# Hybrid layer on eight cores: products with C in a ring of their own, one double product with B in eight on VectorE, and a rebuilt beginning

## The chip, the cores and the metric

One Trainium2 chip; the program runs on 8 cores, each with one element of the batch (4096 positions of 1024 channels). No core talks to another. The metric is the device time of the slowest core in microseconds.

## The reference, cut to what matters

```python
x = x + attn_a(layernorm(x))      # x_proj = x @ B_w.T; h = A*h + x_proj; y = h @ C_w.T + x * D
x = x + ffn(layernorm(x))         # w -> clip(round(w / mean|w|), -1, 1) * mean|w|;  x @ w.T
x = x + attn_b(layernorm(x))      # the heavy one, below
x = x + ffn(layernorm(x))

# attn_b: D_INNER = 2048, 16 states, DT_RANK = 64
xz = x @ W_in;  x_branch, z_branch = split(xz)
x_conv = silu(causal_conv4(x_branch) + conv_b)
dt_low, Bm, Cm = split(x_conv @ W_x)
dt = sigmoid(dt_low @ W_dt + b_dt) * 0.099 + 0.001
for t:  h = exp(dt_t * A) * h + (dt_t * x_t) * B_t       # per channel and state
        y_t = sum over the 16 states of h * C_t
out = ((y + x_conv * D) * silu(z_branch)) @ W_out
```

## The kernel before, in words

Time is cut into 8 chunks of 512 positions. The 2048 inner channels are 16 tiles of 128 partitions, taken two by two as 8 pairs (p), and each pair goes through 16 states (n). So there are 8 x 8 x 16 = 1024 scan steps. A step, for a pair and a state, is:

- `e` (ScalarE, line 877): the decay exp(dt * A) of each of the two tiles, into one of three banks of `ps_dec`. It waits for the scan three decays earlier.
- `u0` (VectorE, line 1066) and `u1` (GpSimd, line 922): once for two steps, dt * x times the rows of B of both states, 128x1024. `u0` serves the pair's first tile, whose dt * x lies in the PSUM bank `ps_v`; `u1` the second, whose dt * x lies in SBUF (`V1`, in `s_ring`). Eight such batches (m) make a pair.
- `s` (VectorE, line 1075): two scans of 512 columns, into the pair H(s) of `s_ring`, a ring of six pairs.
- `cc` (ScalarE, line 882): the last column of both is kept as the carry for the next chunk.
- `z` (GpSimd, line 930): the product with C, in place in H(s). It waits for the scans and, in all chunks but the last, for `cc`.
- `zs` (TensorE, line 749): adds the product to `ps_y` with an identity matrix in f32. A scan waits for the `zs` six steps back, which frees its place.

The rows of B (`bB`) and C (`bC`) are broadcast from memory by the SP queue. After the 16 states `yg` (VectorE, line 1091) gates the pair, and `dx` (ScalarE, line 869) puts x * D into `ps_y` for the next.

Between these steps, in the same queues, runs all the rest (called tile work here) for the next chunk and for the outputs of the last: the norms, their transposes (`tp`, `te`), the feed-forward products (`fm`, `fr`), the first attention (`xp`, `xs`, `ya`, `ra`), the input projection and convolution (`ix`, `xb`, `cv`, `ct`, `xc`), `xd`, the output projection (`oa`, `ob`, `or`) and the gate (`zm`, `zt`, `g`). A norm is `sm`/`nm`/`sq`/`ve` on ScalarE and VectorE, then `rs`, a power on GpSimd (line 911), then `nb`, `app` on ScalarE (lines 780 and 787).

The order is fixed when the program is built. `order()` writes one list of stages, and each engine takes its own stages of it in that order. A step has two slots of 2 us. `Plan` holds assumed loads of TensorE, ScalarE and VectorE in each slot and puts tile work where it fits; `rs` is put one slot after `ve`, `nb` two slots after `ve` or later. In `order()` the sum `zs` of step i-2 comes at the end of step i, behind the tile work of that step, and `cc` of step i-1 before the decay of step i+1.

Before the first scan all weights are converted: 12 rounds of load (`wl`, 2 MB), cast on GpSimd (`wc`, line 907) and store (`ws`, 1 MB), two staging places in `s_ring`. Chunk 0's input projection loads its weights back from what the rounds stored. VectorE makes the 64 diagonals of the convolution (line 945), splits the bias in three parts (`cbx`, lines 978 to 990) and makes the ternary feed-forward weights (`tsum` line 973, `tern` lines 993 to 1005).

## Time and profile before

| | |
|---|---|
| median of 3 runs | 4258.34 us (4251.72, 4258.34, 4434.76) |
| profiled execution, its own time | 4252.47 us |
| its span on the slowest core | 4250.9 us (the cores: 4198.1 to 4250.9) |
| busy: GpSimd (POOL), VectorE (DVE), TensorE (PE), ScalarE (ACT) | 86%, 84%, 81%, 60% |
| 16 DMA engines | 71% of their time, 791 MB |

How to read it: the busy share is an average over the whole span, and the engines take turns in being the one that the others wait for. So the profile is cut into stretches: the beginning, the scan steps, the tail, and then one chunk at the starts of its pairs. A row of such a cut gives, after the stretch, its length, the busy us of PE, PEld (weight loads), DVE, ACT and POOL with their instructions in brackets, the granted TensorE clock as a share of full speed (2.4 GHz), the DMA share and GB/s. A row of a group of instructions gives line, engine, operation, tiles, shapes and count, then busy us, mean ns of one, and the idle time of the engine just before them with what ended it. A row of a timeline gives start, duration, instruction and, in brackets, the idle time before it.

### The profile page before, as it was taken

To read this page: it belongs to the slowest core of one execution; us is meant where nothing else is said; L and a number is where in the kernel's file an instruction comes from. 1 tells how busy PE (TensorE), PEld (TensorE's weight loads), DVE (VectorE), ACT (ScalarE), POOL (GpSimd) and SP (SyncE) were. 2 spreads that over 40 slices of the span, in tenths; PEclk is the share of its full clock that TensorE was granted. 3 is DMA by queue.
4 is the path that set the end of the run, shared out by engine and by line. 5 is a ranking of instruction groups with operands and counts; after the bars stand their busy time and mean duration, and the time that the engine had idled before them with its cause. 6 is when DMAs were issued, how large, how long until landed. Compare 5 with 4: busy or idle time off the path is not lost.

```text
span 4250.9 us, 60228 instructions; the slowest of 8 cores (4198.1 to 4250.9 us)
## 1 busy us (share of the span) xinstructions
PE 3427.5 (81%) x11140; PEld 1439.2 (34%) x11140; DVE 3562.5 (84%) x3767; ACT 2529.6 (60%) x4899; POOL 3645.2 (86%) x1617
## 2 busy tenths in 40 slices
PE   1557887878988889888988789887898889886767
PEld 1223332333333333333333333333333333332223
DVE  5128898988999889888988889988899889999993
ACT  2337665567656765567655676567655776564552
POOL 0239999989999989988999889998999889999993
PEclk9779999999999999999999999998999899999999
DMA  3785877767667576865777687776866778778773
GB/s 104 243 264 165 215 186 176 188 183 201 187 180 214 165 202 180 184 195 168 205 177 193 170 195 190 179 207 160 213 184 189 195 171 209 184 195 188 161 178 103
DMA packets 328645, 791.48 MB, mean 186 GB/s; under 512 B 37011, under 2 KB 56723, under 8 KB 321299
## 3 DMA queue, kind: packets, MB, share of 16 engines
q1 hardware_dynamic: 328278, 787.63, 70.9%
q14 instruction: 264, 2.16, 0.2%
q8 instruction: 103, 1.69, 0.2%
HBM read 736.64 MB, written 50.86 MB: 185 GB/s over the span
## 4 chain that ended last, share of the span: by engine, by line
PE 39%; DVE 15%; issue 15%; DMA 12%; POOL 10%; ACT 7%; DVEq 1%; SPq 1%; ACTq 0%; POOLq 0%
PE ps_y L749 19%; DVE s_ring L1075 9%; DMA s_ring<-bcr 6%; POOL s_ring L930 5%; POOL s_ring L922 4%; ACT ps_dec L877 3%; DVE s_ring L1066 2%; PE ps_b L712 2%; PE ps_a L712 2%; PE ps_a L703 2%; PE ps_b L703 2%; PE ps_b L694 2%; PE ps_a L694 1%; DMA s_w<-wlin_t 1%; PE ps_a L741 1%
## 5 line engine op out<-in xcount | busy, mean ns | idle before, releaser
L930 POOL TENSOR_TENSOR s_ring<-s_ring 128x1024 f32<-128x1024 f32 x1024 | 2400.6, 2360 | 291.8 <-ACT s_Hcar L882 198.2
L749 PE MATMUL ps_y<-s_ring,s_ident 128*128 128x512 f32 x4096 | 2072.6, 639 | 327.5 <-POOL s_ring L930 269.3
L1075 DVE TENSOR_TENSOR_SCAN s_ring<-ps_dec,s_Hcar,s_ring 128x512 f32<-128x512 f32 x1792 | 2212.9, 1268 | 136.7 <-ACT ps_dec L877 88.3
L877 ACT ACTIVATE ps_dec<-s_dt,s_Aneg 128x512 f32<-128x512 f32 x2048 | 1393.7, 686 | 338.2 <-DVE s_ring L1075 335.4
L749 PEld LDWEIGHTS ps_y<-s_ring,s_ident 128*128 128x128 f32 x4096 | 794.2, 203 | 1245.9 <-issue 1192.4
L922 POOL TENSOR_TENSOR s_ring<-s_ring 128x1024 f32<-128x1024 f32 x512 | 1208.9, 2361 | 7.2 <-DMA s_ring<-bcr 7.2
L1066 DVE TENSOR_TENSOR s_ring<-ps_v,s_ring 128x1024 f32<-128x1024 f32 x512 | 613.4, 1198 | 6.8 <-DMA s_ring<-bcr 6.8
L882 ACT COPY s_Hcar<-s_ring 128x2 f32<-128x2 f32 x896 | 168.8, 188 | 401.1 <-DVE s_ring L1075 400.2
L1075 DVE TENSOR_TENSOR_SCAN s_ring<-ps_dec,s_ring 128x512 f32<-128x512 f32 x256 | 301.4, 1209 | 20.7 <-POOL s_ring L922 10.9
L1091 DVE SCALAR_TENSOR_TENSOR s_yg<-s_zg,ps_y 128x512 bf16<-128x512 f32 x128 | 82.0, 682 | 117.3 <-PE ps_y L749 117.1
L907 POOL CAST s_yg<-s_ring 128x4096 bf16<-128x4096 f32 x12 | 43.2, 3600 | 147.8 <-DMA s_ring<-Win 109.6
L664 PE MATMUL ps_a<-s_identb,s_xln 128*128 128x128 bf16 x512 | 51.0, 259 | 132.0 <-ACT s_xln L787 121.9
L741 PE MATMUL ps_a<-s_xm,s_winz 128*128 128x512 bf16 x504 | 125.6, 394 | 38.7 <-DMA s_winz<-win_t 29.2
L741 PE MATMUL ps_b<-s_xm,s_winz 128*128 128x512 bf16 x520 | 129.0, 393 | 27.5 <-DMA s_winz<-win_t 20.0
L712 PE MATMUL ps_b<-s_xm,s_winx 128*128 128x512 bf16 x504 | 126.8, 397 | 17.5 <-DMA s_winx<-win_t 11.8
L694 PE MATMUL ps_b<-s_w,s_xm 128*128 128x512 bf16 x520 | 126.3, 387 | 12.6 <-ACT s_xm L796 6.6
L703 PE MATMUL ps_a<-s_w,s_yg 128*128 128x512 bf16 x528 | 125.8, 384 | 11.0 <-DMA s_w<-wlin_t 11.0
L860 ACT COPY ps_dec<-s_dt 128x512 f32<-128x512 f32 x128 | 75.3, 588 | 98.5 <-DVE s_ring L1075 98.3
L712 PE MATMUL ps_a<-s_xm,s_winx 128*128 128x512 bf16 x520 | 126.8, 388 | 8.2 <-DMA s_winx<-win_t 5.7
L694 PE MATMUL ps_a<-s_w,s_xm 128*128 128x512 bf16 x504 | 121.8, 385 | 11.6 <-ACT s_xm L796 5.8
L1046 DVE SCALAR_TENSOR_TENSOR s_xc<-s_xc,ps_b 128x512 f32<-128x512 f32 x65 | 43.8, 673 | 103.3 <-ACT s_xc L834 103.1
L869 ACT ACTIVATE ps_y<-s_xc,s_Db 128x512 f32<-128x512 f32 x128 | 87.2, 681 | 70.7 <-DVE s_yg L1091 70.5
(154 smaller groups left out, 2896.1 us busy)
## 6 DMA issues: line engine op xcount, KB each, us to landing
s_ring<-bcr SPq DMA_DIRECT2D x512, 512.0 KB, 5.0
s_ring<-bcr SPq DMA_DIRECT2D x1024, 256.0 KB, 5.8
s_w<-wlin_t SPq DMA_DIRECT2D x48, 1024.0 KB, 8.1
s_winx<-win_t SPq DMA_DIRECT2D x128, 256.0 KB, 5.3
s_winz<-win_t SPq DMA_DIRECT2D x128, 256.0 KB, 6.2
s_x<-x SPq DMA_DIRECT2D x32, 512.0 KB, 4.6
s_ring<-Win SPq DMA_DIRECT2D x8, 2048.0 KB, 12.4
park<-s_x SPq DMA_DIRECT2D x32, 512.0 KB, 5.0
```

Of the source, the lines that this page charges most:

```text
L694: last = pe.matmul(ps[:, :], x_t(c)[:, TC * i + 128 * b:TC * i + 128 * (b + 1)], tile(s_w[h], i), start=(i == 0), stop=(i == KD - 1))
L703: last = pe.matmul(ps[:, :], YG(c, KD * e + i)[:, 128 * b:128 * (b + 1)], tile(s_w[e], i), start=(e == 0 and i == 0), stop=(e == 1 and i = ...
L712: last = pe.matmul(ps[:, :], s_wx[j % 2][:, 128 * i:128 * (i + 1)], tile(x_t(c), i), start=(i == 0), stop=(i == KD - 1))
L741: last = pe.matmul(ps[:, :], s_wz[jj][:, 128 * i:128 * (i + 1)], tile(x_t(c), i), start=(i == 0), stop=(i == KD - 1))
L749: last = pe.matmul(tile(ps_y, jj), s_ident[:, :], H(step_no(c, p, n))[:, jj, :], start=False, stop=(n == NST - 1), skip_group_check=True)
L869: act.activation(tile(ps_y, jj), XC(c, j), AF.Identity, scale=s_Db[:, j:j + 1]).then_inc(sem[k], 1)
L877: act.activation(DEC(*st), tile(s_dt[p % 2], jj), AF.Exp, scale=s_Aneg[:, a:a + 1]).then_inc(sem[k], 1)
L882: act.copy(s_Hcar[:, a:a + 2], H(step_no(c, p, n))[:, :, TC - 1]).then_inc(sem[k], 1)
L922: pool.tensor_tensor(UU(q, 1), both(V1), BB(q), ALU.mult).then_inc(sem[k], 1)
L930: pool.tensor_tensor(H(s), H(s), both(CB(s)), ALU.mult).then_inc(sem[k], 1)
L1066: v.tensor_mul(UU(q, 0), both(ps_v[:, :]), BB(q)).then_inc(sem[k], 1)
L1075: v.tensor_tensor_scan(H(s)[:, jj, :], DEC(*("e", c, p, n, jj)), U(s, jj), s_Hcar[:, a:a + 1] if c else 0.0, ALU.mult, ALU.add).then_inc(s ...
```

## The change

- **Own ring for the products.** H becomes a ring of three pairs, and `z` writes into a second ring Z of three pairs. `z` no longer waits for `cc`, but for `zs` three steps back; a scan waits for `z` and `cc` three steps back. `zs` reads Z.
- **`ux`.** In the batch m = 5 of each pair (`ON_DVE`) the second tile's double product runs on VectorE, between the two scans of a step, instead of `u1` on GpSimd. Its inputs V1 and B both lie in SBUF.
- **Order within a step.** `zs` of step i-2 comes at the beginning of step i, ahead of its tile work; `cc` comes behind the decay and the first scan; `yg` and `dx` come up to half a step earlier. The planner's assumed loads are shifted to match.
- **Norms.** `nb` is put five slots after `ve` or later (`NORM_WAIT`) instead of two; `rs` stays where it is.
- **Beginning.** x is loaded first; the small tables are loaded by ScalarE's queue; the casts of three small weights and the 64 diagonals are made on GpSimd ahead of all its stages; the bias is split as 128x16 and enters the convolution through a 96-row matmul (`s_cb3`, `s_pick`); the feed-forward weights are staged in `s_xc`; there are three staging places for the rounds; chunk 0's projection reads the cast weights in SBUF (no `wx` in chunk 0); five PSUM banks instead of two serve tile work before the first scan; rounds 3 to 11 are placed along the projections; `tsum` comes before the first attention's scan and `tern` after its residual adds.

```diff
+NORM_WAIT = 5
+ON_DVE = 5
-            self.load["PE"][s] = {5: 0.0, 7: 3.9}.get(s % 32, 1.95 if s % 2 else 0.0)
+            self.load["PE"][s] = {4: 0.0, 6: 3.9}.get(s % 32, 0.0 if s % 2 else 1.95)
@@ place_norm
             plan.put(s + 1, ("rs", c, w, b // 2))
+            s += NORM_WAIT
             for k in (b - 1, b):
-                t = max([s + 2] + [t + 1 for t in tp[:max(0, k - 1)]])
+                t = max([s] + [t + 1 for t in tp[:max(0, k - 1)]])
@@ place_front
+    if c == 0:
+        plan.put(s - 3, ("tsum",), ("tmm",))
+        plan.put(ra[-1] + 2, ("tern",), ("yb",))
+        plan.put(ra[-1] + 4, ("wk", 4), ("wk", 5))
@@ place_heavy
-        plan.put(ix[-2] + 1, ("wx", c, j))
+        if c:
+            plan.put(ix[-2] + 1, ("wx", c, j))
+        if c == 0 and j in (3, 7, 11):
+            place_round(plan, 3 + j // 4, ix[-1] + 1)
+            if j == 11:
+                for i in range(6, 12):
+                    place_round(plan, i, ix[-1] + 1 + 4 * (i - 5))
+def place_round(plan, i, t):
+    plan.put(t, ("wc", i))
+    plan.put(t + 2, ("ws", i))
+    if i + 3 < 12:
+        plan.put(t + 2, ("wl", i + 3))
 def place_weights(plan):
-    for i in range(12):
-        plan.put(28 + 6 * i, ("wl", i), ("wc", i))
-        plan.put(36 + 6 * i, ("ws", i))
+    plan.put(1, ("wf", 0), ("wf", 1), ("wl", 0), ("wl", 1))
+    plan.put(6, ("cbt",), ("cbx",))
+    plan.put(10, ("dgs", 0), ("dgs", 1), ("wl", 2))
+    for i in range(3):
+        place_round(plan, i, 20 + 2 * i)
@@ order, the steps
             yield ("bC",) + steps[i + 1]
+        if n == 3:
+            yield ("zs",) + steps[i - 3]
+        if n != 2 and i >= 2:
+            yield ("zs",) + steps[i - 2]
         if i:
             yield ("z",) + steps[i - 1]
-        if even and q + 1 < len(batches):
+        if even and q + 1 < len(batches) and batches[q + 1][2] != ON_DVE:
             yield ("u1",) + batches[q + 1]
         for jj in range(2):
-            if jj == 0 and i and steps[i - 1][0] + 1 < nch:
-                yield ("cc",) + steps[i - 1]
...
             yield ("s", c, p, n, jj)
             if jj == 0 and not even and q + 1 < len(batches):
                 yield ("u0",) + batches[q + 1]
+            if jj == 0 and even and q + 1 < len(batches) and batches[q + 1][2] == ON_DVE:
+                yield ("ux",) + batches[q + 1]
+            if jj == 0 and i and steps[i - 1][0] + 1 < nch:
+                yield ("cc",) + steps[i - 1]
...
             yield from tl.get(slot + jj, ())
-            if jj == 1 and n == 3:
-                yield ("zs",) + steps[i - 3]
-            if jj == 1 and n != 2 and i >= 2:
-                yield ("zs",) + steps[i - 2]
@@ build_nc
-    H = lambda s: pair(s_ring, s % 6)
+    H = lambda s: pair(s_ring, s % 3)
+    Z = lambda s: pair(s_ring, 3 + s % 3)
-    stage_of = lambda i: s_ring[:, 4096 * (i % 2):4096 * (i % 2 + 1)]
+    stage_of = lambda i: s_ring[:, 4096 * (i % 3):4096 * (i % 3 + 1)]
@@ TensorE, ix
-                        pe.wait_ge(*after("wx", c, j))
+                        pe.wait_ge(*(after("wx", c, j) if c else after("wc", j // 4)))
+                        wx = s_wx[j % 2] if c else cast_of(j // 4)[:, 1024 * (j % 4):1024 * (j % 4 + 1)]
@@ GpSimd, ahead of its stages
+                pool.wait_ge(stg, 48)
+                pool.tensor_copy(s_wa[:, :], s_dt[0][:, :]).then_inc(cast, 1)
+                pool.tensor_copy(s_ca[:, :], s_dt[1][:, :]).then_inc(cast, 1)
+                pool.tensor_copy(s_wdt[:, :], stage_dt).then_inc(cast, 1)
+                pool.wait_ge(ready, 8)
+                for j in range(NJ):
+                    for i in range(4):
+                        pool.tensor_single_scalar(diag_of(j // 8)[...], s_ident[:, :], s_cw[...], ALU.mult).then_inc(dgb, 1)
@@ GpSimd, z
                         pool.wait_ge(*after("s", c, p, n, 1))
-                        if c + 1 < NCH:
-                            pool.wait_ge(*after("cc", c, p, n))
-                        pool.tensor_tensor(H(s), H(s), both(CB(s)), ALU.mult).then_inc(sem[k], 1)
+                        if s >= 3:
+                            pool.wait_ge(*after("zs", *step(s - 3)))
+                        pool.tensor_tensor(Z(s), H(s), both(CB(s)), ALU.mult).then_inc(sem[k], 1)
@@ VectorE
+                    elif k == "ux":
+                        _, c, p, m = st
+                        q = batch_no(c, p, m)
+                        v.wait_ge(*after("bB", c, p, m))
+                        v.wait_ge(*after("s", *step(2 * q - 3), 1))
+                        v.tensor_mul(UU(q, 1), both(V1), BB(q)).then_inc(sem[k], 1)
...
-                        if s >= 6 and jj == 0:
-                            v.wait_ge(*after("zs", *step(s - 6)))
+                        if s >= 3 and jj == 0:
+                            v.wait_ge(*after("z", *step(s - 3)))
+                            if step(s - 3)[0] + 1 < NCH:
+                                v.wait_ge(*after("cc", *step(s - 3)))
```

## Rows read from the trace of the kernel before

**Rows 1.** Three stretches: beginning, scan steps, tail.

```profile
0.00:297.00 297.00, 127.01 (x518) 55.14 (x518) 87.20 (x176) 82.25 (x154) 49.16 (x24) 0.81 0.67 205
297.00:4184.00 3887.00, 3250.08 (x10395) 1361.76 (x10396) 3461.55 (x3562) 2432.26 (x4723) 3594.69 (x1592) 0.94 0.72 186
4184.00:4251.00 67.00, 50.43 (x228) 22.30 (x226) 13.74 (x30) 15.05 (x22) 1.38 (x2) 0.90 0.25 95
```

**Rows 2.** Groups of instructions on the profile's page, whole span.

```profile
L930 POOL TENSOR_TENSOR s_ring<-s_ring 128x1024 f32<-128x1024 f32 x1024 | 2400.6, 2360 | 291.8 <-ACT s_Hcar L882 198.2
L1075 DVE TENSOR_TENSOR_SCAN s_ring<-ps_dec,s_Hcar,s_ring 128x512 f32<-128x512 f32 x1792 | 2212.9, 1268 | 136.7 <-ACT ps_dec L877 88.3
...
L1066 DVE TENSOR_TENSOR s_ring<-ps_v,s_ring 128x1024 f32<-128x1024 f32 x512 | 613.4, 1198 | 6.8 <-DMA s_ring<-bcr 6.8
...
L907 POOL CAST s_yg<-s_ring 128x4096 bf16<-128x4096 f32 x12 | 43.2, 3600 | 147.8 <-DMA s_ring<-Win 109.6
```

**Rows 3.** Stretches: pairs 1, 4, 6 of chunk 4; then four pairs of chunk 7.

```profile
2313.20:2384.90 71.70, 56.59 (x212) 25.35 (x211) 57.74 (x62) 49.12 (x90) 57.71 (x29) 0.92 0.75 195
...
2517.10:2576.30 59.20, 57.13 (x188) 23.33 (x188) 54.00 (x53) 39.00 (x92) 55.70 (x25) 1.00 0.87 214
...
2639.10:2694.50 55.40, 50.45 (x125) 19.58 (x124) 52.41 (x49) 32.22 (x63) 55.40 (x25) 0.97 0.71 164
...
3909.20:4131.20 222.00, 153.28 (x328) 55.87 (x328) 202.91 (x184) 113.15 (x168) 221.58 (x98) 0.93 0.74 160
```

**Rows 4.** Timeline of GpSimd, then of VectorE, in pair 6 of chunk 4.

```profile
2657.66 2.38 POOL L922 TENSOR_TENSOR s_ring<-s_ring 128x1024 f32<-128x1024 f32 x1
2659.96 4.71 POOL L930 TENSOR_TENSOR s_ring<-s_ring 128x1024 f32<-128x1024 f32 x2
2664.58 2.40 POOL L922 TENSOR_TENSOR s_ring<-s_ring 128x1024 f32<-128x1024 f32 x1
...
2667.08 2.46 DVE L1075 TENSOR_TENSOR_SCAN s_ring<-ps_dec,s_Hcar,s_ring 128x512 f32<-128x512 f32 x2 [0.45 <-POOL s_ring L922]
```

**Rows 5.** Waits: us in all, times, longest; first and last of ScalarE's four.

```profile
POOL s_ring L930 <- ACT s_Hcar L882: 198.2, 146, 4.6
...
DVE s_ring L1075 <- ACT ps_dec L877: 97.7, 56, 4.4
...
ACT s_stA L780 <- POOL s_stA L911: 55.4, 14, 9.1
...
ACT s_stD L780 <- POOL s_stD L911: 19.5, 10, 3.7
```

**Rows 6.** Timelines of the beginning: VectorE, TensorE, GpSimd.

```profile
17.79 12.62 DVE L945 TENSOR_SCALAR s_xm<-s_ident,s_cw 128x128 bf16<-128x128 f32 x64
...
39.47 0.15 DVE L1011 TENSOR_SCALAR s_stA<-s_stA 128x1 f32<-128x1 f32 x1
...
66.25 1.22 DVE L978 TENSOR_SCALAR s_xc<-s_xc 3x2048 f32<-3x2048 f32 x1
...
77.72 2.34 DVE L990 SCALAR_TENSOR_TENSOR s_wdt<-s_xc,s_ident,s_wdt 3x2048 bf16<-3x2048 f32 x1
...
88.34 8.74 DVE L973 TENSOR_REDUCE s_small<-s_ring 128x1 f32<-128x4096 f32 x2
...
103.33 8.88 DVE L1005 SCALAR_TENSOR_TENSOR s_w<-s_ring,s_thr,s_yg 128x4096 bf16<-128x4096 f32 x2
...
172.68 3.33 PE L712 MATMUL ps_b<-s_xm,s_winx 128*128 128x512 bf16 x8 [1.30 <-ACT s_xm L796]
...
268.15 13.89 PE L729 MATMUL ps_b<-s_xc,s_wxd 128*96 128x512 f32 x32
...
54.71 0.69 POOL L911 TENSOR_TENSOR s_stA<-s_stA,s_konst 128x2 f32<-128x2 f32 x1 [9.49 <-ACT s_stA L776]
...
284.61 3.60 POOL L907 CAST s_yg<-s_ring 128x4096 bf16<-128x4096 f32 x1 [6.31 <-DMA s_ring<-Wout]
```

**Rows 7.** An operation with two SBUF inputs on VectorE, GpSimd idle (beginning).

```profile
L963 DVE TENSOR_TENSOR s_xc<-s_xc,s_da 128x1024 f32<-128x1024 f32 x1 | 1.2, 1226 | 0.1
```

More of the change, by code:

```diff
@@ L61, in fits @@
             late = max(0.0, late + load + (us if s == slot else 0.0) - T)
-            if s >= slot and late > LIMIT[name] and (name != "PE" or s % 2 == 0):
+            limit = 0.9 if name == "PE" and s % 32 == 3 else LIMIT[name]
+            if s >= slot and late > limit and (name != "PE" or s % 2):
                 return False
@@ L88, in tile @@
         while True:
-            if self.taken[start] < 2 and self.fits(matmuls[0][1], start):
+            if self.taken[start] < self.banks and self.fits(matmuls[0][1], start):
                 made, s = [], start
@@ L316, with second @@
 }
+def second(c, p, m):
+    return ("ux" if m == ON_DVE else "u1", c, p, m)
 def lane(st):
@@ L335, in banks @@
     bank, before = {}, {}
-    user, since = [None, None], [0, 0]
+    user, since = [None] * 5, [0] * 5
+    first = seq.index(("dm", 0, 0, 0))
     for i, st in enumerate(seq):
-        for e in range(2):
+        for e in range(5):
             if user[e] == st:
@@ L345, in banks @@
         elif st[0] in EMPTIED:
-            e = min(range(2), key=lambda e: since[e])
+            e = min(range(5 if i < first else 2), key=lambda e: since[e])
             assert since[e] < i, st
@@ L522, in _ @@
                         done_on = sem[lane(st)]
[L523 removed]
+                    if k == "xi" and st[1]:
                         _, c, b = st
@@ L595, in _ @@
                             sp.wait_ge(*after("bo", c))
-                        if q >= 2:
+                        if q < 2:
+                            sp.wait_ge(*after("wc", 11))
+                        else:
                             sp.wait_ge(*after("u0", *batch(q - 2)))
-                            sp.wait_ge(*after("u1", *batch(q - 2)))
+                            sp.wait_ge(*after(*second(*batch(q - 2))))
                         sp.dma_start(out=BB(q), in_=rows(c, 2 * m)).then_inc(done_on, 16)
@@ L618, in _ @@
                         i = st[1]
-                        sp.wait_ge(*(after("wc", i - 2) if i >= 2 else after("tern")))
+                        if i >= 3:
+                            sp.wait_ge(*after("wc", i - 3))
+                        elif i == 2:
+                            sp.wait_ge(*after("dgs", 0))
+                            sp.wait_ge(*after("dgs", 1))
+                            sp.dma_start(out=blocks(s_wxd[:, :], NJ), in_=d_Wx.rearrange("(k p) m -> p k m", p=128)).then_inc(wxs, 16)
                         if i < 8:
@@ L669, in _ @@
                         pe.wait_ge(*after("te", c, "A", NB - 1))
-                        pe.wait_ge(ready, RW)
+                        pe.wait_ge(cast, 1)
                         for i in range(KD):
@@ new lines, in _ @@
+                v.tensor_copy(s_da3[:, 2 * DM:3 * DM], rest).then_inc(ready, 1)
+                v.memset(s_cbs[:, :], 0.0)
+                v.memset(s_pick[:, :], 0.0).then_inc(tiny, 1)
+                v.tensor_scalar_mul(s_cb[:, :], s_cb[:, :], 0.5).then_inc(tiny, 1)
+                v.wait_ge(tiny, 3)
+                for q in range(3):
+                    v.tensor_copy(s_pick[32 * q:32 * q + NJ, :], s_identb[32 * q:32 * q + NJ, 32 * q:32 * q + NJ])
+                    last = v.tensor_copy(s_cbs[:, 32 * q:32 * q + NJ], s_cb[:, :])
+                    if q < 2:
+                        last.then_inc(tiny, 1)
+                        v.wait_ge(tiny, 4 + 2 * q)
+                        v.tensor_sub(s_cb[:, :], s_cb[:, :], s_cbs[:, 32 * q:32 * q + NJ]).then_inc(tiny, 1)
+                        v.wait_ge(tiny, 5 + 2 * q)
@@ L966, in _ @@
+                last.then_inc(ready, 1)
                 v.wait_ge(aexp, 2)
@@ L1088, in _ @@
                         elif c == 0 and p == 0:
-                            for i in range(2):
-                                v.wait_ge(*after("ws", 10 + i))
+                            v.wait_ge(*after("ws", 3))
+                            v.wait_ge(*after("ws", 10))
                         v.scalar_tensor_tensor(YG(c, 2 * p + jj), s_zg[jj][:, :], 0.5, tile(ps_y, jj), ALU.mult, ALU.mult).then_inc(sem[k], 1)
```

179 lines of the change are left out of this document (85 added, 94 removed).

## The prediction

> **What bounds the kernel now.** The three stretches come first [rows 1]: 297 us of beginning, 3887 us of scan steps, 67 us of tail. In the scan steps GpSimd is busy 3595 of 3887 us, VectorE 3462, TensorE 3250: three engines between 84% and 92%, so the mean says little. The groups of instructions [rows 2] give the prices: a product with C takes 2.36 us on GpSimd (1024 of them), a scan 1.27 us and a double product with B 1.20 us on VectorE. Cutting one chunk at its pairs shows that the bound changes [rows 3]. I number the pairs of a chunk 0 to 7.
> - Pair 6, and all four pairs of the last chunk's end (222.0 us, so 55.5 each), are GpSimd's: it is busy all the time. The timeline shows its rate [rows 4]: two products with C start to next start in 4.62 us, a double product with B in 2.30, so 24 of them need about 55.4. VectorE has 50.7 to 52.4 us of work there and is seen waiting for a double product of GpSimd (0.45 us).
> - Pair 4 is TensorE's: 57.1 of 59.2 us. Pairs 0 and 5 are of its kind.
> - Pair 1 (and 2 and 3, which are of its kind) is nobody's: 71.7 us, with VectorE busy 57.7, GpSimd 57.7, TensorE 56.6. This time is latency.
>
> The waits [rows 5] tell which. ScalarE stands still for GpSimd's powers of the layer norms: four rows, one for each norm, 144.5 us in all (the longest 55.4, the shortest 19.5). The decays queued behind come late, and VectorE's scans wait 97.7 us for them. GpSimd waits 198.2 us for ScalarE's copy of the carry, but nearly all of it in pairs where GpSimd is not the bound.
>
> The beginning is a chain [rows 6]. VectorE makes 64 diagonals (12.6 us) and reaches the first norm only at 39.5 us; the split of the bias occupies it until 80.1 us while the residual adds wait; sum and ternary weights take 88.3 to 112.2. So the first projection of the heavy part starts at 172.7 us, its last part at 268.2, and the last of 12 casts at 284.6. The casts wait 147.8 us for loads [rows 2].
>
> **The change, part by part.** The sum is made against the profiled execution's 4252.5 us, 5.9 under the median of the three runs.
>
> *Beginning.* The x blocks are loaded first, the small tables move to ScalarE's queue, the diagonals and three casts move to GpSimd, the bias is split on 16 columns instead of 2048, and sum and ternary leave the path. Step by step:
> - First norm at about 20 us instead of 39.5 on ScalarE and VectorE. But its power sits behind 64 diagonals and three casts on GpSimd. A small GpSimd operation is bounded by the 3.60 us cast of 4096 columns (0.11 us for 128 columns) and by the 0.69 us of a power [rows 6], so 64 take 7 to 44 us; I take 0.35 each, 22 us, since a launch lies in both. Then the powers come at 45 us. Against the present ones, the second at 54.7, the front gains some 7 us (it is followed by the same steps).
> - The bias split (13.8 us) goes from the path. The sum (8.7 us) runs while VectorE waits for TensorE, and the ternary weights (about 14 us) run beside the second norm's ScalarE steps. So 23.9 us become about 5. With the 7 us above and a few more from four blocks that no longer come one by one, the projection starts at about 125 instead of 172.7.
> - From there it now takes 95.5 us to the last part, because each projection's weights go out to memory and back. Chunk 0's 16 reloads (4 MB) fall away and TensorE reads the casts. At the pace of TensorE this stretch would be about 65 us; then 28.8 us to the first scan as now (268.2 to 297): 219. The other path is the weight rounds. Six rounds remain after the twelfth projection (about 174 us); a round costs now its 3.60 us cast and 12.3 us of waiting, 15.9 in all, and with three staging places and less traffic I take 8 to 10. That ends at 222 to 234, and 8.8 us later scanning starts, as now (284.6 + 3.6 to 297).
> I take 230, a gain of 67. Ends: 35 (rounds stay at 15.9 us, small operations at 0.69) and 95 (both free). All DMAs moved stay inside this stretch; only ScalarE's eight issues are new in its queue, before its first work.
>
> *One double product of eight from GpSimd to VectorE* (64 in all). GpSimd loses 2.30 us per pair. VectorE gets one operation with both inputs in SBUF. The nearest rows: the same product with one input in PSUM, 1.20 us beside a busy GpSimd [rows 2], and a subtraction of this size with both inputs in SBUF, 1.23 us, while GpSimd was idle [rows 7]. I take 1.20; no row shows such an operation beside a GpSimd product, so the upper end is a whole GpSimd operation waited for, 2.36 + 1.20 = 3.56 us, and the lower end 1.20, as nothing excuses the work itself. In GpSimd's pairs (pairs 6 and 7 of chunks 1 to 6, five of chunk 0, seven of chunk 7: 24) GpSimd then needs 53.2 and VectorE 51.9 to 53.6. I take 1.7 of the 2.3 us: 41 us. In TensorE's pairs it is hidden by VectorE's 5 to 7 idle us: 0. In the 22 latency pairs VectorE pays it: +26 us. The load for B is now freed by VectorE; nothing else moves in that queue.
>
> The Trainium skill, in SBUF — State Buffer, section "Who interferes with whom", says that a VectorE instruction with two SBUF inputs and a GpSimd instruction that reads SBUF exclude each other for their whole length. No run here shows it yet; by it the sum would be some 50 us higher, and it is the first rival.
>
> *Three more slots between a norm's power and its use.* ScalarE reaches the step later, when GpSimd has got to it. The 144.5 us should mostly go, but what counts is VectorE's 97.7 us of waiting for decays; 80 of them go, since the copy of the carry also moves behind the decay. What is late next in these pairs is the residual add that waits for TensorE. The norm chain grows by 12 slots a chunk and pushes projections towards pairs 5 and 6, where TensorE has 5 us free: 0, with an end of +20.
>
> *Products with C in their own ring.* A product no longer waits for the copy of the carry. The 198.2 us are idle time of an engine that is the bound elsewhere, so 0 beyond the above (lower end -40). New waits: a scan waits for the product three steps before, with all of VectorE's queue behind it; a product waits for the sum on TensorE three steps before, with the powers behind it. GpSimd runs about one product and a half behind in its own pairs, so both hold; 0, upper end +25.
>
> *The sum moved ahead of the tile work on TensorE.* It must now wait for its product before TensorE may turn to the step's tile work. Priced at 0 since GpSimd is less late in pairs 1 to 3; see the last rival.
>
> **Sum:** 4252.5 - 67 - 41 + 26 - 80 = 4090.
>
> **Rivals.**
> 1. *The two-input product and GpSimd block each other* (chance 0.27). In GpSimd's pairs GpSimd needs 53.2 + 1.2 and VectorE 1.2 more for the rest of a running product: they gain 1.0 instead of 1.7, 17 us. The 22 latency pairs pay 1.2 each, 26, and pairs 4 and 5 some 8. Time 4140, and 4180 if the wait is always a whole product. For: GpSimd is busy 92% of the stretch, so a collision is the rule. Against: no row shows one. This is the Trainium skill's rule of above.
> 2. *The latency pairs don't move* (0.13). VectorE's waits pass from the decays to the residual adds, so the 80 us stay: 4170. For: TensorE, too, waits in pair 1 (56.6 of 71.7). Against: the power's wait stops ScalarE's whole queue.
> 3. *All stalls shrink* (0.14). With the copy of the carry gone the latency pairs lose another 3.6 us each (as much as the 80 us above give each of the 22), down to about 64 where pair 1 has 71.7, still above VectorE's 57.7 + 1.2: 4010.
> 4. *TensorE held by the sum: slower than before* (0.08). Place: TensorE's queue at each step's beginning. The sum of step i-2 now precedes the tile work of step i; where GpSimd is a product behind, TensorE stands about 2 us and every add or gate on VectorE comes late by that. There are 65 such VectorE steps in a chunk (16 feed-forward adds, 8 and 8 other residual adds, 16 convolution and 16 gate steps, one scan), 520 in all; at 162/520 = 0.31 us each the gain is gone, at 0.5 us it is 4350. For: GpSimd's lag of [rows 4]. Against: in pair 4 TensorE is itself late, so its products are ready.
>
> **Numbers.** The forecast case has 0.38, 4060 to 4125 by its own ends. The range 4005 to 4185 takes in rivals 1, 2 and most of 3, and leaves out rival 4 and the far ends. About 2%, 85 us, is what can be told from no change here: 4173. Below it lie the forecast, rival 3, nearly all of rival 1 and half of rival 2: faster 0.76; within 0.18; slower 0.06.
>
> **What would show it.** The first scan at 230 us. GpSimd's pairs at 53.7 us. The two-input product at 1.20 us and the GpSimd operation next to it at 2.36; anything longer in either is rival 1. ScalarE's waits for the powers near zero and VectorE's for decays under 20 us. If TensorE's wait for products with C (now the cheap idle time of GpSimd's pairs) appears in pairs 1 to 3 with adds waiting for TensorE behind it, rival 4 holds. A first scan later than 260 us would make the first term wrong.

## The result, and the profile after

The changed kernel takes 4260.9 us (median of all six runs), the kernel before beside it 4259.1. In some executions of either kernel the cores of one die, or of both, run at a lower granted clock and the time is longer, so the ratios below (with a 95% interval) and the times beside them leave such executions out. The ratio is then 0.9951 [0.9936, 0.9966]: half a per cent faster, where 4.0% was forecast. The profiled execution has 4234.7 us with a span of 4233.1, against 4252.5 and 4251.

The three stretches first, with the columns of [rows 1] (stretch; busy time and instructions of TensorE, its weight loads, VectorE, ScalarE and GpSimd; granted clock, DMA share, GB/s), cut where GpSimd begins its first scan step:

```profile
0.00:282.00 282.00, 114.63 (x519) 53.09 (x519) 63.49 (x111) 82.92 (x155) 90.36 (x91) 0.81 0.68 200
282.00:4166.00 3884.00, 3218.58 (x10396) 1340.98 (x10397) 3619.57 (x3626) 2430.76 (x4723) 3492.75 (x1528) 0.95 0.73 187
4166.00:4233.10 67.10, 50.97 (x227) 22.16 (x225) 13.75 (x30) 15.27 (x22) 1.38 (x2) 0.89 0.27 95
```

The beginning gained 15 us of the 67 forecast. The scan steps take 3884 us where they took 3887: of the 95 us forecast there, nothing came. GpSimd is busy 102 us less, VectorE 158 us more, though only 64 x 1.20 = 77 us of work moved to it. The same chunk, pairs 1, 4 and 6, and then four pairs of chunk 7, as in [rows 3]:

```profile
2303.30:2366.20 62.90, 55.10 (x203) 24.39 (x202) 56.54 (x59) 42.89 (x81) 55.55 (x26) 0.97 0.74 193
2491.50:2553.30 61.80, 51.95 (x188) 22.61 (x185) 59.99 (x66) 46.34 (x93) 55.70 (x26) 1.00 0.89 235
2617.30:2676.40 59.10, 52.72 (x167) 21.07 (x166) 56.98 (x54) 37.03 (x83) 53.88 (x24) 1.00 0.74 186
3886.20:4113.70 227.50, 155.28 (x328) 56.16 (x328) 223.08 (x188) 112.71 (x168) 212.73 (x94) 0.92 0.72 157
```

Pair 1 fell from 71.7 to 62.9 us. Pair 6 rose from 55.4 to 59.1, pair 4 from 59.2 to 61.8, and the four pairs of chunk 7 from 222.0 to 227.5, with VectorE now busy 223.1 of them. With every chunk from 1 to 6 cut that way (a pair begins with its first product with C) and averaged, on the slowest core of each kernel, pairs 1 to 3 gained 5.5, 2.2 and 5.7 us and pairs 0, 4, 5, 6 and 7 lost 2.8, 1.5, 0.8, 6.1 and 0.4: 13.4 gained and 11.6 lost in each chunk. So the change did gain time where it was meant to, and something took nearly all of it back elsewhere.

The groups of instructions on the page name one suspect (busy time and mean ns; idle time before them and what ended most of it):

```profile
L995 POOL TENSOR_TENSOR s_ring<-s_ring 128x1024 f32<-128x1024 f32 x1024 | 2430.4, 2388 | 385.8 <-DMA s_ring<-bcr 241.9
L1113 DVE TENSOR_TENSOR s_ring<-s_ring 128x1024 f32<-128x1024 f32 x64 | 165.4, 2585 | 25.8 <-DMA s_ring<-bcr 25.8
L1124 DVE TENSOR_TENSOR s_ring<-ps_v,s_ring 128x1024 f32<-128x1024 f32 x512 | 612.3, 1196 | 7.6 <-DMA s_ring<-bcr 7.5
```

L1113 is the product moved to VectorE: 2.59 us each, where the same product with one input in PSUM (L1124) takes 1.20. The list of one line's instructions gives its shortest, median and longest:

```profile
L1113 DVE TENSOR_TENSOR s_ring<-s_ring x64: 1194/2328/5614, 310.1 to 4136.2; 128x1024 f32<-128x1024 f32 x64
```

Some take exactly the bare 1.19 us, two took 5.61. What lies between is seen in the timelines of GpSimd and of VectorE (start, duration). The usual case first, in pair 7 of chunk 4:

```profile
2700.15 5.63 POOL L995 TENSOR_TENSOR s_ring<-s_ring 128x1024 f32<-128x1024 f32 x2
...
2700.41 3.17 DVE L1113 TENSOR_TENSOR s_ring<-s_ring 128x1024 f32<-128x1024 f32 x1
```

VectorE's product starts 0.26 us after the first of two GpSimd products and lasts about as long as the rest of that one and a bare 1.19 us. The second GpSimd product is the one that waits now: the two take 5.63 us instead of 4.67. The costly case, in pair 4 of chunk 7:

```profile
3961.44 2.38 POOL L987 TENSOR_TENSOR s_ring<-s_ring 128x1024 f32<-128x1024 f32 x1
3963.75 4.67 POOL L995 TENSOR_TENSOR s_ring<-s_ring 128x1024 f32<-128x1024 f32 x2
3970.90 2.35 POOL L995 TENSOR_TENSOR s_ring<-s_ring 128x1024 f32<-128x1024 f32 x1 [2.48 <-DVE s_ring L1135]
...
3964.49 5.01 DVE L1113 TENSOR_TENSOR s_ring<-s_ring 128x1024 f32<-128x1024 f32 x1
3969.42 2.45 DVE L1135 TENSOR_TENSOR_SCAN s_ring<-ps_dec,s_Hcar,s_ring 128x512 f32<-128x512 f32 x2
```

VectorE's product starts at 3964.49, inside the first of two GpSimd products that stand back to back until 3968.42. Here it does not slip in between them. It ends at 3969.50, 1.1 us after the second: one bare product. Then the scans are late by those 4 us, and GpSimd, which has no more work without them, stands 2.48 us. Of the 64 products of this core ten wait for two GpSimd products (3.44 to 5.61 us; 10 to 14 of the 64 by core), four of them in the four pairs of chunk 7 above; 47 wait for one or the rest of one, and seven for hardly anything. What decides between one and two is open: the same GpSimd operations stand around both cases.

The waits (us in all, times, longest) name the second suspect:

```profile
POOL s_ring L995 <- DMA s_ring<-bcr: 241.9, 120, 6.5
POOL s_ring L995 <- DVE s_ring L1135: 122.3, 110, 4.0
DVE s_ring L1135 <- ACT ps_dec L929: 3.9, 13, 0.8
ACT s_stA L829 <- POOL s_stA L976: 27.6, 1, 27.6
```

GpSimd waited 72.8 us for the rows of C before (36 to 73 by core) and waits 241.9 now. The cores of this execution differ: cores 6 and 7 wait 86.9 and 106.6 us and have spans of 4108 and 4113, the six others wait 174 to 242 and have 4166 to 4233. That the two go together is no proof: in `e1_port` below all cores wait 193 to 251 us and have 4131 to 4175. VectorE's wait for decays fell from 97.7 to 3.9 us [rows 5], and in the scan steps ScalarE waits for no power of the norms: its one wait left here, of 27.6 us, is the first of the beginning. The loads are issued by SyncE, in one order. Its queue (SPq), and then GpSimd, in pair 1 of chunk 4:

```profile
2303.81 2.21 SPq L641 DMA_DIRECT2D s_ring<-bcr  x2
2313.97 0.32 SPq L593 DMA_DIRECT2D s_w<-wlin_t  x1
2314.45 0.32 SPq L635 DMA_DIRECT2D s_ring<-bcr  x1
2317.41 0.32 SPq L593 DMA_DIRECT2D s_w<-wlin_t  x1
2317.83 0.71 SPq L641 DMA_DIRECT2D s_ring<-bcr  x1
...
2324.56 2.34 POOL L995 TENSOR_TENSOR s_ring<-s_ring 128x1024 f32<-128x1024 f32 x1 [4.41 <-DMA s_ring<-bcr]
```

L593 is a load of weights of the output projection, whose place comes free late. SyncE stands at it from 2306 to 2314; the load of B (L635) and that of C (L641) stand behind it, and ten microseconds later GpSimd waits 4.41 us for a row of C.

### The profile page after: what moved, and what is told of

The parts are those of the page before. It is cut to its first block, busy times and chain, and to the rows that moved or that the text cites. A ratio compares the mean times of both kernels' runs of the same rounds, so it can differ in the third digit from the quotient of the medians.

```text
span 4233.1 us, 61417 instructions; the slowest of 8 cores (4108.1 to 4233.1 us)
## 1 busy us (share of the span) xinstructions
PE 3384.2 (80%) x11141; PEld 1416.2 (33%) x11141; DVE 3696.8 (87%) x3766; ACT 2528.9 (60%) x4900; POOL 3584.5 (85%) x1620
## 4 chain that ended last, share of the span: by engine, by line
PE 27%; DMA 19%; issue 16%; DVE 15%; POOL 13%; ACT 7%; SPq 2%; DVEq 1%; ACTq 0%; POOLq 0%
PE ps_y L796 12%; DMA s_ring<-bcr 11%; DVE s_ring L1135 9%; POOL s_ring L995 8%; POOL s_ring L987 4%; DMA s_winz<-win_t 3%; ACT ps_dec L929 3%; DVE s_ring L1124 3%; DMA y<-s_x 2%; PE ps_a L788 2%; PE ps_b L748 1%; PE ps_b L788 1%; PE ps_a L758 1%; PE ps_b L758 1%; PE ps_a L748 1%
## 5 line engine op out<-in xcount | busy, mean ns | idle before, releaser
L995 POOL TENSOR_TENSOR s_ring<-s_ring 128x1024 f32<-128x1024 f32 x1024 | 2430.4, 2388 | 385.8 <-DMA s_ring<-bcr 241.9
L796 PE MATMUL ps_y<-s_ring,s_ident 128*128 128x512 f32 x4096 | 2049.6, 630 | 470.2 <-POOL s_ring L995 446.2
L796 PEld LDWEIGHTS ps_y<-s_ring,s_ident 128*128 128x128 f32 x4096 | 766.8, 198 | 1386.2 <-issue 1339.9
L987 POOL TENSOR_TENSOR s_ring<-s_ring 128x1024 f32<-128x1024 f32 x448 | 1057.5, 2361 | 8.4 <-DMA s_ring<-bcr 8.3
L1124 DVE TENSOR_TENSOR s_ring<-ps_v,s_ring 128x1024 f32<-128x1024 f32 x512 | 612.3, 1196 | 7.6 <-DMA s_ring<-bcr 7.5
L788 PE MATMUL ps_b<-s_xm,s_winz 128*128 128x512 bf16 x528 | 146.2, 427 | 91.4 <-DMA s_winz<-win_t 62.1
L788 PE MATMUL ps_a<-s_xm,s_winz 128*128 128x512 bf16 x496 | 139.9, 433 | 64.9 <-DMA s_winz<-win_t 26.2
L1113 DVE TENSOR_TENSOR s_ring<-s_ring 128x1024 f32<-128x1024 f32 x64 | 165.4, 2585 | 25.8 <-DMA s_ring<-bcr 25.8
L748 PE MATMUL ps_b<-s_w,s_yg 128*128 128x512 bf16 x480 | 114.8, 385 | 6.9 <-DMA s_w<-wlin_t 4.3
L788 PEld LDWEIGHTS ps_b<-s_xm,s_winz 128*128 128x128 bf16 x528 | 53.6, 105 | 190.0 <-issue 151.3
L906 ACT ACTIVATE s_dt<-s_dt,s_konst 128x512 f32<-128x512 f32 x128 | 104.2, 814 | 12.2 <-ACT s_dt L902 0.4
L758 PE MATMUL ps_a<-s_xm,s_winx 128*128 128x512 bf16 x448 | 108.9, 387 | 0.9 <-ACT s_xm L845 0.9
```

The costliest lines, as they stand in the source:

```text
L748: last = pe.matmul(ps[:, :], YG(c, KD * e + i)[:, 128 * b:128 * (b + 1)], tile(s_w[e], i), start=(e == 0 and i == 0), stop=(e == 1 and i = ...
L758: last = pe.matmul(ps[:, :], wx[:, 128 * i:128 * (i + 1)], tile(x_t(c), i), start=(i == 0), stop=(i == KD - 1))
L788: last = pe.matmul(ps[:, :], s_wz[jj][:, 128 * i:128 * (i + 1)], tile(x_t(c), i), start=(i == 0), stop=(i == KD - 1))
L796: last = pe.matmul(tile(ps_y, jj), s_ident[:, :], Z(step_no(c, p, n))[:, jj, :], start=False, stop=(n == NST - 1), skip_group_check=True)
L987: pool.tensor_tensor(UU(q, 1), both(V1), BB(q), ALU.mult).then_inc(sem[k], 1)
L995: pool.tensor_tensor(Z(s), H(s), both(CB(s)), ALU.mult).then_inc(sem[k], 1)
```

## The experiments

The kernel before ran beside every group; ratios are to it.

**The port.** Experiment `e1_port` changes the source of one input:

```diff
-  v.tensor_mul(UU(q, 1), both(V1), BB(q))
+  v.tensor_mul(UU(q, 1), both(ps_v[:, :]), BB(q))
```

> The changed kernel, but the double product on VectorE reads the PSUM bank of the pair's first tile (ps_v) instead of V1 in SBUF, so it has one SBUF input; that eighth of the products with B is therefore of the wrong tile. Theory 1 (the two-input product and GpSimd exclude each other, and in GpSimd's pairs it waits for every queued product): its mean falls from 2.59 to 1.20 us, no product with C stays above 2.45 us, the pairs that were 56.8 us come to 53.2 to 53.8, and the time falls by 80 to 130 us. Theory 2 (what ate the gain is the sum placed ahead of TensorE's tile work, with the load queue late behind it): the product falls to 1.20 us too, but the time by less than 40 us, since GpSimd's waits for the rows of C (242 us) stay.

Measured: 0.9793 [0.9760, 0.9826]. Its row on the page:

```profile
L1113 DVE TENSOR_TENSOR s_ring<-ps_v,s_ring 128x1024 f32<-128x1024 f32 x64 | 77.3, 1208 | 24.4 <-DMA s_ring<-bcr 24.4
```

1.21 instead of 2.59 us, and no GpSimd product with C takes over 2.45 us (3.38 in the changed kernel). Four pairs of chunk 7 fall from 56.9 us each to 53.1 to 54.9 by core, and the whole kernel by 0.9793/0.9951 = 1.6%, 67 us, a little less than the 80 to 130 that the first theory had. The block between the two engines is shown, with its price. GpSimd's wait for rows of C is still 232.9 us, so that is another matter.

`e2_no_ux` leaves the rest of the change and gives the product back to GpSimd (`ON_DVE = -1`, and the planner's assumed load of slot 16 kept).

> The changed kernel with all double products of the second tile on GpSimd again (nothing on VectorE between its scans), the planner's assumed loads kept. Theory 1: GpSimd's pairs come back to 55.4 us from 56.8, the latency pairs lose VectorE's 2.6 us each, the time falls by 40 to 80 us. Theory 2: the shift costs nothing net, so the time stays within 20 us of the changed kernel's or rises, as GpSimd has 64 x 2.3 us more to do.

Measured: 0.9898 [0.9861, 0.9934], 4224.6 us. That is between the two expectations. The moved product as built costs 0.5%, some 23 us, instead of bringing the 15 that the sum had for it (41 - 26); the intervals leave room for 6 to 40. Without the block it would be worth 0.9793/0.9898, 1.1%. What the rest brings, 1%, is still far from the 147 us forecast for it.

**The order on TensorE.** `e3_old_sum` is the changed kernel with the sums, the D product and the gates in their old places, and the planner's load tables and its rule for TensorE's slots with them (shown: the sum alone):

```diff
-  if n == 3: yield ("zs",) + steps[i - 3]
-  if n != 2 and i >= 2: yield ("zs",) + steps[i - 2]
   if i: yield ("z",) + steps[i - 1]
...
   yield from tl.get(slot + jj, ())
+  if jj == 1 and n == 3: yield ("zs",) + steps[i - 3]
+  if jj == 1 and n != 2 and i >= 2: yield ("zs",) + steps[i - 2]
```

> The changed kernel with the old order of a step for the sum, yg and dx (the sum behind the step's tile work) and the matching assumed loads. Theory 2: GpSimd's waits for the rows of C fall from 242 to below 120 us and the time falls by 40 to 100 us. Theory 1: the waits may move, but GpSimd's pairs stay at 56.8 us and the time within 30 us.

Measured: 1.0019 [0.9988, 1.0049]. The trace has lower granted clocks than that of the changed kernel, so its waits are only a hint; on core 7 (0.905 against 0.951) they are:

```profile
POOL s_ring L994 <- PE ps_y L795: 168.0, 84, 6.8
POOL s_ring L994 <- DMA s_ring<-bcr: 89.6, 57, 4.7
```

With the sum at the end of the step GpSimd waits 168.0 us (139 to 225 by core) for TensorE to give back a buffer, where it waits 16.2 (16 to 32) in the changed kernel; `e8_ring` below has 81 to 112 us of the same wait at granted clocks of 0.938 to 0.946. The rows of C are waited for 90 to 201 us by core, where the changed kernel has 87 to 242, so the new order may well have a part in the late rows. But the kernel is 0.7% slower, not 40 us or more faster. So the new order as a whole (sum, gates and D product) does not cost time; it brings some.

**The norms' slots alone.** `e4_norm_wait` is the kernel before with one number changed:

```diff
-  t = max([s + 2] + [t + 1 for t in tp[:max(0, k - 1)]])
+  t = max([s + 5] + [t + 1 for t in tp[:max(0, k - 1)]])
```

> The kernel before with one edit: nb five slots after ve instead of two. If the wait for the powers held the latency pairs up: ScalarE's waits for powers fall from 144.5 us to under 40, VectorE's for decays from 97.7 to under 40, pairs 1 to 3 fall by 4 to 6 us each, and the time by 60 to 100 us. Rival (the waits pass to the residual adds, the longer norm chain pushes work into TensorE's pairs): the waits go and the time stays within 25 us.

Measured: 0.9934 [0.9905, 0.9963], 28 us. On core 0:

```profile
POOL s_ring L930 <- ACT s_Hcar L882: 109.7, 95, 3.5
POOL s_ring L930 <- DMA s_ring<-bcr: 94.9, 50, 5.8
DVE s_ring L1075 <- ACT ps_dec L877: 21.5, 17, 2.9
```

The wait for decays falls from 97.7 to 21.5 us as it should, and the copy of the carry with it (198.2 to 109.7). In the mean of chunks 1 to 6 on the slowest cores pairs 2, 3 and 5 get shorter (65.7 to 58.6, 65.7 to 60.6 and 62.8 to 58.6 us), but pair 1, the longest, stays (69.2 and 69.7), and pairs 0, 4, 6 and 7 get longer (pair 6 from 55.7 to 60.6). So less than half of the 76 us arrives, and 28 us is near the rival's 25, not in the 60 to 100 expected. The rows of C are waited for longer, too: 90 to 166 us by core, where the kernel before has 36 to 73. With the three slots alone, then, the rows already come later.

**The load queue.** `e5_loads_later` is `e2_no_ux` with every load and store of the tile work kept back until the next step's loads of B and C are out:

```diff
   if i + 1 < len(steps):
       yield ("bC",) + steps[i + 1]
+  yield from kept
+  kept = []
...
-  yield from tl.get(slot + jj, ())
+  for st in tl.get(slot + jj, ()):
+      if st[0] in ("lw", "wx", "dg", "wz", "pk", "yo", "xi", "rl", "bo"): kept.append(st)
+      else: yield st
```

> The run without the VectorE product (all double products on GpSimd), and one edit more: in the SP queue the loads and stores of the tile work come behind the rows of B and C of the next step, so that a load waiting for late tile work on TensorE no longer stands ahead of the rows of C. If this queue is what makes the rows late: GpSimd's waits for the rows of C fall from 212 us to under 100, and the time falls by 20 to 60 us against that run. Rival (the rows are late because the memory is slow): the waits stay above 170 us and the time within 10 us. Second rival: weights come late to TensorE instead, and the time rises.

Measured: 0.9662 [0.9624, 0.9699], 4114.4 us. GpSimd's wait:

```profile
POOL s_ring L1003 <- DMA s_ring<-bcr: 90.3, 58, 5.3
```

Against `e2_no_ux` (211.6 us in that row; 143 to 213 by core there, 22 to 90 here) this is 2.4%, about 100 us where 20 to 60 was expected, with not a byte nor an operation less. It is the largest single effect of the study: most of what the change won elsewhere had been lost in SyncE's queue.

**The beginning.** `e6_begin` is `e2_no_ux` with the diagonals back on VectorE, ahead of the sum, and four instead of two places for their loads (a projection's convolution needs 128 KB of them):

```diff
-  for j in range(NJ): for i in range(4): pool.tensor_single_scalar(diag_of(...), ...)
+  (the same loop on v, ahead of tensor_reduce)
-  sp.wait_ge(*after("cv", c, j - 2)); sp.dma_start(out=s_dg[j % 2][:, :], ...)
+  sp.wait_ge(*after("cv", c, j - 4)); sp.dma_start(out=s_dg[j % 4][:, :], ...)
```

> The run without the VectorE product, with two edits in the beginning: the 64 diagonals are made on VectorE (ahead of the sum of the feed-forward weights) instead of on GpSimd, and the convolution's diagonals have four places instead of two. If GpSimd's 37 us of small operations and the diagonals' loads behind 2 MB loads are what ate the forecast gain: the first power at about 35 us instead of 65.7, the projection starts at about 128 instead of 148.7, TensorE's three waits of 13 to 15 us for diagonals go, and the first scan comes at 225 to 240 instead of 282; the time falls by 40 to 55 us. Rival (the weight rounds bound the beginning by their volume): the first scan stays above 260.

Measured: 0.9905 [0.9866, 0.9943]. The first product with C starts at 242.8 us instead of 285.0 in `e2_no_ux`, so the beginning is shorter by about 40, but the total is that of `e2_no_ux`, where 40 to 55 us less was expected. GpSimd waits for rows of C again:

```profile
POOL s_ring L990 <- DMA s_ring<-bcr: 238.8, 118, 5.2
```

From the first product with C to the last the profiled execution needs 3897 us, that of `e2_no_ux` 3880: 17 of the 42 us are lost there. The intervals of the two ratios (some 16 us each way) exclude that the whole gain of the beginning arrives, but leave room for nearly half of it. That the queue took the rest is argued, not shown. `e7_all` is `e5_loads_later` and `e6_begin` together:

> Both of the above edits together. If they are independent, the sum of their two gains; expected 0.965 to 0.98 of the kernel before.

Measured: 0.9608 [0.9546, 0.9671], 4082.8 us, with 67.0 us of waits for rows of C. Against `e5_loads_later` that is 0.6%, some 24 us, less than the intervals. The first product with C starts 30 us earlier (250.6 against 280.7), so here all of it may arrive, or little.

**The ring on its own.** `e8_ring` is `e4_norm_wait` with the products in a ring of three pairs of their own and no wait for the carry; the sum stays at the step's end:

```diff
-  H = lambda s: pair(s_ring, s % 6)
+  H = lambda s: pair(s_ring, s % 3)
+  Z = lambda s: pair(s_ring, 3 + s % 3)
-  pool.wait_ge(*after("cc", c, p, n)); pool.tensor_tensor(H(s), H(s), both(CB(s)), ALU.mult)
+  pool.wait_ge(*after("zs", *step(s - 3))); pool.tensor_tensor(Z(s), H(s), both(CB(s)), ALU.mult)
```

> The kernel before with nb five slots after ve, as measured (0.9934), and the two rings of three pairs alone: the product no longer waits for the copy of the carry, the scan waits for product and copy three steps back, the sum stays at the end of the step. If the wait for the copy costs nothing, as forecast: the 110 us of waits for the copy go to zero and the time stays within 10 us of that run. Rival: it falls by 20 us or more. Second rival (the sum at the end of the step comes too late for a ring of three): it rises by 20 us or more, with GpSimd and VectorE waiting for TensorE's sum.

Measured: 0.9944 [0.9920, 0.9967]; `e4_norm_wait` had 0.9934. The wait for the carry is zero, and its time stands in other rows:

```profile
POOL s_ring L931 <- PE ps_y L750: 111.9, 46, 7.1
POOL s_ring L931 <- DMA s_ring<-bcr: 124.6, 80, 5.4
```

Then the later loads were added to each of these two. `f1_wait_loads` is `e4_norm_wait` with them, `g1_ring_loads` is `e8_ring` with them:

> The kernel before with nb five slots after ve (0.9934) and, in the SP queue, the loads and stores of the tile work behind the rows of B and C of the next step. If the load queue bounds any kernel of this layout once ScalarE's waits are gone, this one falls to 0.975 or lower, and the new order of the step isn't needed for it. If the queue became a bound only through the change (tile work later on TensorE behind the sum), it gains less than 0.5% and stays above 0.988.

> The kernel before with nb five slots after ve, the two rings of three pairs and the later loads in the SP queue: all that is needed for GpSimd to wait neither for the copy of the carry nor for the rows of C, but with the sum still at the end of a step. Each of the two edits alone gained nothing (0.9944 and 0.9963 against 0.9934). If they only work together: 0.97 to 0.98. If the sum's new place at the beginning of the step is needed as well: 0.988 or more, with GpSimd waiting for TensorE's sum (112 us in the run with the rings alone) and VectorE for GpSimd's products.

Measured: 0.9963 [0.9935, 0.9992] and 0.9986 [0.9951, 1.0020]. The first kernel:

```profile
POOL s_ring L938 <- DMA s_ring<-bcr: 39.2, 26, 4.5
POOL s_ring L938 <- ACT s_Hcar L890: 197.8, 139, 5.5
```

And the second:

```profile
POOL s_ring L939 <- PE ps_y L758: 157.0, 59, 6.9
POOL s_ring L939 <- DMA s_ring<-bcr: 53.4, 29, 5.3
```

Both lose more than half of their wait for rows of C (90 to 166 us by core in `e4_norm_wait`, 90 to 128 in `e8_ring`, at most 53 here), and neither gets faster: the time goes to the carry in the first and to TensorE's sum in the second. With the products' ring and the new order of a step too (`e5_loads_later`, which also has the new beginning) the same edit of the queue is worth 2.4%. So GpSimd's three waits, for the carry, for the sum and for the rows, stand in for one another in these traces: one or two of them taken away show nothing (`e2_no_ux`, without carry and sum, has 0.9898, of which 15 us or 0.35% are the beginning's). Which part of the new order it takes, and whether the ring must be there, no run separates.

**The product again, on the mended queue.** `f2_all_ux` is `e7_all` with the moved product of the change; `f3_all_port` has that product read PSUM, as in `e1_port`; `f4_held` instead keeps GpSimd off for that one time:

```diff
   # GpSimd's product with C of state n
   pool.wait_ge(*after("s", c, p, n, 1))
+  if n == 2 * ON_DVE - 3:
+      pool.wait_ge(*after("ux", c, p, ON_DVE))
```

> The best run so far (0.9608: no product on VectorE, loads later, new beginning) with the sixth double product on VectorE as in the change. If the exclusion is a cost of its own, independent of the queue: 0.5 to 1% slower than 0.9608, GpSimd's pairs at 56.8 us. Rival (in the freed kernel VectorE has room for it): equal or faster.

> As the run before it, but the product reads the PSUM bank of the first tile (one eighth of the products with B is of the wrong tile). This is what the move would bring without the exclusion: 0.945 to 0.955, the product at 1.20 us, GpSimd's pairs at 53.2.

> The best run with the sixth double product on VectorE, and GpSimd's last product ahead of it (of state 7) held until VectorE's product is done, so that VectorE's can wait for one running product at most and not for two in a row. If the exclusion lasts for the whole queue of GpSimd: no product on VectorE takes over 3.7 us (5.6 before), the mean is 1.8 to 2.4, and GpSimd's pairs come to 55.5 or less, 0.955 to 0.965 of the kernel before. Rival (GpSimd loses as much by being held): 56.8 or more as before.

Measured: 0.9709 [0.9634, 0.9785], 0.9540 [0.9471, 0.9608] and 0.9553 [0.9489, 0.9617]. The moved product (shortest, median, longest) in the first:

```profile
L1121 DVE TENSOR_TENSOR s_ring<-s_ring x64: 1195/2542/5616, 273.3 to 4020.2; 128x1024 f32<-128x1024 f32 x64
```

in the second:

```profile
L1121 DVE TENSOR_TENSOR s_ring<-ps_v,s_ring x64: 1195/1199/1225, 269.7 to 3943.0; 128x1024 f32<-128x1024 f32 x64
```

and in the third, on core 2:

```profile
L1123 DVE TENSOR_TENSOR s_ring<-s_ring x64: 1197/1215/3339, 280.9 to 3970.8; 128x1024 f32<-128x1024 f32 x64
```

The block costs 1.7% here (0.9709/0.9540), about as much as in the changed kernel (1.6%), and GpSimd's pairs take 56.8 us in the first, 53.1 in the second. With GpSimd held for that one product, 34 of the 64 go through at 1.2 us and the others wait for at most one; the mean is 1.66 us, below the 1.8 to 2.4 expected, and GpSimd's pairs take 54.5. One of the long cases left, in the same kernel's timelines of VectorE and GpSimd:

```profile
3807.28 3.21 DVE L1123 TENSOR_TENSOR s_ring<-s_ring 128x1024 f32<-128x1024 f32 x1
...
3807.03 2.38 POOL L1000 TENSOR_TENSOR s_ring<-s_ring 128x1024 f32<-128x1024 f32 x1
3810.70 7.02 POOL L1000 TENSOR_TENSOR s_ring<-s_ring 128x1024 f32<-128x1024 f32 x3 [1.29 <-DVE s_ring L1123]
```

The product with C already under way is waited for (until 3809.41), but no second one follows it. `f4_held` computes all of the reference and took 4049.4 us, 190 us less than the kernel before and some 170 less than the change as built (4.5% and 4.0%). Against `e7_all`, which leaves the product on GpSimd, its gain of 0.6% is within the intervals.

## Why the prediction was wrong, step by step

**The moved product: the step fell, and rival 1 was the case.** I took 1.20 us from the row of a PSUM operand and from one beside an idle GpSimd. It measured 2.59. This is the Trainium skill's rule in SBUF — State Buffer, section "Who interferes with whom", that a VectorE operation with two SBUF inputs and a GpSimd operation that reads SBUF block one another for their length; the trace agrees that they do, and `e1_port` shows the cost to be theirs. Rival 1 had the size, 50 us or at its upper figure 90 against the 67 measured, but not where it falls. It counted the rest of one running product, or a whole one. The runs show ten to fourteen of the 64 waiting for two, up to 5.61 us, the four pairs of chunk 7 among them. VectorE is the next engine in GpSimd's pairs, and GpSimd waits for its scans: so these pairs went to 56.9 us where the forecast said 53.7, and rival 1 had them still gain 1.0. The term of -41 +26 was +23 in truth; without the block it would have been some -45 (0.9793/0.9898), so for an unblocked product -15 was too small a gain.

**The load queue: the step that I left out.** The sentence that nothing else moves in SyncE's queue was true of the loads of B alone. The tile work was planned anew, with a longer norm chain, and the places of the weight loads shifted against those of C, whose rows came late: 72.8 us of waits became 241.9. I had read the row of before as small and did not ask what stands ahead of those loads. `e5_loads_later` puts about 100 us on it. By that figure it took back most of what the norms' slots and the sum's new place brought. Part of it comes with the norms' slots, since `e4_norm_wait` has 90 to 166 us of these waits with nothing else changed; what brings the rest is not settled.

**The norms' slots: the waits went as forecast, the term of 80 us did not follow.** In the changed kernel the wait for powers is gone from the scan steps, decays are 3.9 us (forecast under 20), and pairs 1 to 3 are faster by 4.5 us in the mean where the sum had 80 us over 22 pairs less 1.2 for the product, 2.5. But `e4_norm_wait` alone gave 28 us, and it left pair 1, from which I had read the latency, where it was; pairs 2, 3 and 5 gained and four others gave part of it back. Pair 1 moves only in the runs with the new order of a step (63.7 us in the changed kernel, 63.9 in `e2_no_ux`, 68.5 in `e8_ring` with the old order). That some of its gain was booked under the right term is luck. Rival 2 is refuted for the change as a whole (the pairs did move), though with the slots alone pair 1 did what it says; rival 3 is refuted in its own form: pair 1 of chunk 4 fell to 62.9 us, as it asked, but not all stalls shrank. My step from waits that vanish to time that goes was too direct, since TensorE's and GpSimd's pairs inherit work and late loads.

**The ring: right.** No gain from the carry's wait by itself: `e8_ring` shows 0. What I did not see is that such a wait can be worth something once the others are gone, too: only the runs with both the ring and the new order gain from the queue's repair.

**The sum ahead on TensorE: 0 forecast, a gain measured.** Rival 4 had a wrong sign: the old order is 0.7% slower, and `g1_ring_loads`, which has it, gains nothing from the queue's repair.

**The beginning: mechanism right, term mis-sized, 15 instead of 67 us.** Timelines of GpSimd, TensorE and SyncE after, against [rows 6]:

```profile
28.59 37.12 POOL L954 TENSOR_SCALAR s_ring<-s_ident,s_cw 128x128 bf16<-128x128 f32 x64
65.68 1.37 POOL L976 TENSOR_TENSOR s_stA<-s_stA,s_konst 128x2 f32<-128x2 f32 x2
148.69 3.57 PE L758 MATMUL ps_dec<-s_xm,s_yg 128*128 128x512 bf16 x8 [1.30 <-ACT s_xm L845]
180.82 0.59 PE L767 MATMUL ps_dec<-s_pick,s_cb 96*128 96x512 bf16 x1 [15.12 <-DMA s_dg<-cdiag]
208.05 0.58 PE L767 MATMUL ps_dec<-s_pick,s_cb 96*128 96x512 bf16 x1 [12.70 <-DMA s_dg<-cdiag]
235.54 0.59 PE L767 MATMUL ps_a<-s_pick,s_cb 96*128 96x512 bf16 x1 [12.91 <-DMA s_dg<-cdiag]
164.25 0.45 SPq L665 DMA_DIRECT2D s_ring<-Win  x1
164.86 20.87 SPq L614 DMA_DIRECT2D s_dg<-cdiag  x4
```

A small operation on GpSimd took 0.58 us, not 0.35, which makes 15 us of the delay: the powers came at 65.7 us instead of 45, and the first projection at 148.7 instead of 125. Then TensorE stood three times, 40.7 us together, for diagonals of the convolution; each time the load is issued just behind a load of a 2 MB weight block and lands 14 to 16 us later, where loads of diagonals take 6 in the median. So the last part of the projections runs at 250.4, and GpSimd's first product with C starts at 285.1, where 219 to 234 was worked out for the start of the scanning. I had priced the weight rounds, and not the small loads that go between them. `e6_begin` moves the diagonals and gives their loads more places (7.5 and 6.5 us of TensorE's waits are left) and starts 42 us earlier; the two edits were not measured apart.

**The chances:** the text counts the forecast, rival 3, nearly all of rival 1 and half of rival 2 as faster; by its own figures that is some 0.83, and it gives 0.76.

**In sum:** against the forecast's 4090 the beginning is 52 us late. The product's term is +23 instead of -15, 38 us; what is left of the gap to 4235 is the rows of C, some 55 us net of what the norms and the sum brought beyond their terms. This last figure is only the rest; the queue's own 100 us were measured on `e2_no_ux`.

**Open:** why a good part of the 40 us of `e6_begin` is lost in its scan steps; which part of the new order moves pair 1; when VectorE's product waits for two GpSimd products and not for one; and which stages of the new plan push the loads of C back. Nor is it explained why these loads come earlier on cores 6 and 7 of the changed kernel than on the six others.

## What to carry to other kernels

Before an elementwise operation with two SBUF inputs goes to VectorE beside a busy GpSimd, count the running GpSimd operation as a wait, and sometimes the one behind it; read one input from PSUM, or hold GpSimd by one wait for that moment. In a queue that issues in order, a load that waits for late work holds up every small load behind it, so a replanned chain needs the queue's order read again, and the loads of the bounding engine go first. And where an engine alternates between several waits, price them together: here one or two of three taken away were worth nothing, and the last one, with the other two gone, 2.4%.

## What the runs showed of the hardware that I had not expected

- VectorE's two-input product beside GpSimd's products: 1.19 us alone, 2.59 in the mean; 47 of 64 waited for one GpSimd operation or its rest, ten for two that stood back to back, 5.61 us at most; with one input in PSUM 1.21 us beside the same GpSimd work. GpSimd's own product of 2.36 us took up to 3.38 in the changed kernel, and at most 2.45 in `e1_port`.
- 64 operations of 128x128 take GpSimd 37.1 us (0.58 each) and VectorE 12.6 [rows 6]; in `e6_begin`, on VectorE beside GpSimd's casts, they took it 19.5.
- A load of 128 KB issued just behind one of 2 MB landed 14 to 16 us later and kept TensorE waiting 12.7 to 15.1 us, three times; the median of such loads is 6 us.
